# Image stage of a fused embedding kernel: strided products a set later, diagonals loaded, convolutions in strips, VectorE's nine taps unit by unit

## The chip, the cores and the metric

The kernel runs on one core of a Trainium2 chip. The metric is the device time of one execution in microseconds; the time of a kernel is the median of its runs.

## The reference

The model embeds 64 images of 3 x 84 x 84 and 64 texts of 32 tokens, joins them to 57 tokens of 192 numbers each, and passes these through attention and a mixture of experts. The change touches the image branch alone (all in fp32, cut from the reference):

```python
x = gelu(bn(conv(x, w0, 1, 1), s0, b0))                      # 3 -> 12 channels, 3x3
xr = x in 7 x 7 regions of 12 x 12 pixels, each with its own weights
y = gelu(bn(conv(xr, wdw, 1, 1, groups=G * G * C), sdw, bdw)) # depthwise 3x3, zero padding per region
y = bn(conv(y, wpw, 1, 0, groups=G * G), spw, bpw)            # pointwise per region
x = gelu(y + xr)
x = gelu(bn(conv(x, w1, 4, 0), s1, b1))                       # 4x4, stride 4 -> 48 channels, 21 x 21
x = gelu(bn(conv(x, w2, 2, 0), s2, b2))                       # 2x2, stride 2 -> 10 x 10
x = bn(conv(x, w3, 2, 0), s3, b3)                             # 2x2, stride 2 -> 192 channels, 5 x 5 = 25 tokens
```

## The kernel before

`build_program` runs five stages one after the other: image, text, attention, routing, experts. Each stage is a block that all engines leave together; inside it every engine has its own instruction list, written out in Python in the order in which it runs, and semaphores tie the lists together. No scheduler reorders anything.

The image stage (`image_stage`, L1103) works on 10 sets of 5 regions. On the 128 partitions lie two halves of 60 rows (5 regions x 12 channels), one for each half of the images; a set has 4 units of 8 images a half. For each set:

- *conv0*: TensorE, three matmuls of shifted rows for each of four quadrants, twice (L1331, 24 matmuls a unit); ScalarE takes the two results with a GELU into `y0` (L1441), which has two buffers, one for even sets and one for odd.
- *depthwise*: units 0 to 2 on VectorE (L1535 to L1544): nine taps, a first one that multiplies (L1540, TENSOR_SCALAR) and eight that multiply and accumulate (L1543, SCALAR_TENSOR_TENSOR) into one of `ACCS` = 4 accumulators `acc`. The loops stand so that tap k runs for the three units before tap k+1. ScalarE's `gelu_depthwise` (L1449) reads an accumulator into `y1` and so frees it. Unit 3 (`PE_UNIT`) is done on TensorE, as nine products with diagonal matrices `diag` (`depthwise`, L1342, 36 matmuls for each of two halves j). GpSimd builds the nine diagonals of a set by multiplying an identity with the taps (L1311).
- *pointwise*: TensorE (L1365 and the residual, L1373) into `y2`; ScalarE's `make_taps` (L1469, four instructions) gathers them with GELU into `taps`, sorted by the 16 places of the stride-4 convolution.
- *strided products*, `conv1`: units 0 and 1 are half b = 0, units 2 and 3 half b = 1. SP stores a half of `taps` to DRAM (`store_taps`, L1252) and loads it back as columns (`load_cols`, L1260, which waits until the store has landed); TensorE multiplies them (L1383, 8 matmuls), ScalarE takes the result with GELU into `z1` (`take_conv1`, L1485).

The results of conv0, depthwise, and conv1 go through `ring`, two buffers of PSUM that TensorE fills and ScalarE empties in one common order (`enter_ring` numbers the uses).

The loops of TensorE and ScalarE run over s from 0 to 10. Pass s does the depthwise and pointwise products of set s - 1 between the conv0 of set s + 1. `conv1(s - 2, 1)` comes after the first diagonal half of a pass, and `conv1(s - 1, 0)` at the end of the pass that made its taps:

```python
for s in range(SETS + 1):
    if s >= 1: depthwise(s - 1, 0)
    if s >= 2: conv1(s - 2, 1)
    for i in range(UNITS):
        if s >= 1:
            if i == 2: depthwise(s - 1, 1)
            pointwise(s - 1, i)
        if s + 1 < SETS: conv0(s + 1, i)
    if s >= 1: conv1(s - 1, 0)
```

ScalarE's list has the same shape; `gelu_depthwise(s - 1, 0)` and `(s - 1, 1)` stand at the head of a pass, `(s - 1, 2)` after the first unit. SP's list of a pass loads the inputs of conv0 (`load_x`, L1247), stores taps, loads columns, and swaps a unit's halves (`swap`, L1267), each waiting in order.

When all sets are done, conv2 (L1414) runs over eight blocks of eight images, 4 matmuls each on the whole array, then conv3 (L1427) for 16 groups; VectorE scales and shifts the tokens (L1551, L1553) and SP stores them (L1300). Then the text stage begins with a load on SP (L140). In that stage `convolve` (L378 to L383) has three VectorE instructions in a chain: L378 writes `conv`, L380 waits for it and accumulates, L383 waits for L380 and accumulates.

## Time and profile before

| | us |
|---|---|
| runs shown: lowest, median, highest | 2318.05, 2325.55, 2340.95 |
| the profiled execution | 2334.22 |
| its span | 2332.4 |
| busy in the span: TensorE (matmul) | 1974.0 (85%) |
| VectorE | 1110.4 (48%) |
| ScalarE | 931.9 (40%) |
| GpSimd | 524.7 (22%) |
| first load of the text stage, the image stage's end | 556.61 |

In the rows PE is TensorE's matmuls, PEld its weight loads, DVE VectorE, ACT ScalarE, POOL GpSimd, SPq the DMAs that SP issues. Times are us from the span's start unless marked ns. PEclk is the granted TensorE clock as a share of 2.4 GHz. A timeline row merges neighbours of one line (x24 is 24 instructions); what stands in brackets is how long the engine was idle before and who released it.

### The profile page before, as it was taken

How to read it: one execution, taken by the hardware profiler on the slowest of the kernel's cores; microseconds unless marked ns; L12 is line 12 of the kernel's file. 1: busy time of each engine (PE TensorE's matmuls, PEld its weight loads, DVE VectorE, ACT ScalarE, POOL GpSimd, SP SyncE). 2: the span in 40 equal slices, each digit the busy share in tenths (PEclk: the TensorE clock that was granted, in tenths of full speed). 3: DMA queues.
4: the chain of work that ended last, by engine and by line, in shares of the span. 5: the costliest groups of instructions: out<-in, count | busy, mean ns of one | idle time of the engine just before them, and what ended most of it. 6: DMA issues, size and time to landing. Idle time of an engine off the chain costs nothing. (4 is left out here: it accounts for less than half of the span.)

```text
span 2332.4 us, 41348 instructions
## 1 busy us (share of the span) xinstructions
PE 1974.0 (85%) x14530; PEld 1515.5 (65%) x14530; DVE 1110.4 (48%) x2191; ACT 931.9 (40%) x1795; POOL 524.7 (22%) x414
## 2 busy tenths in 40 slices
PE   8887888765999999648999999999999635989888
PEld 4454455333445454337888888888898535979888
DVE  6976677703666666524444444444444340112111
ACT  2544444331323232154655555565554212323232
POOL 1333222202100100001222222222222372222223
PEclk9898889787999999868999999999999656999899
DMA  5566656532000000132222222222222123542432
GB/s 126 131 156 160 164 123 158 140 96 63 11 19 13 6 13 6 23 124 70 65 66 68 70 62 61 70 71 60 68 64 62 35 73 85 125 108 48 107 78 42
DMA packets 141265, 180.19 MB, mean 77 GB/s; under 512 B 15596, under 2 KB 113904, under 8 KB 138594
## 3 DMA queue, kind: packets, MB, share of 16 engines
q1 hardware_dynamic: 126022, 164.86, 26.5%
q0 software_dynamic: 15104, 13.58, 3.7%
q8 instruction: 74, 1.21, 0.2%
q14 instruction: 65, 0.53, 0.1%
HBM read 169.77 MB, written 63.08 MB: 100 GB/s over the span
## 5 line engine op out<-in xcount | busy, mean ns | idle before, releaser
L1543 DVE SCALAR_TENSOR_TENSOR img_sb_acc<-img_sb_y,img_sb_par,img_sb_acc 128x1152 f32<-128x1152 f32 x240 | 319.8, 1412 | 0.0
L2007 PE MATMUL moe_ps_up_ps<-moe_sb_xT,moe_sb_up_w 96*128 96x128 f32 x1536 | 204.0, 295 | 38.1 <-DMA moe_sb_up_b<-in_up_b 37.2
L730 POOL TENSOR_TENSOR att_sb_v_rows<-att_sb_v_rows,att_sb_v_b 114x768 f32<-114x768 f32 x64 | 117.2, 1831 | 512.1 <-DMA att_sb_v_rows<-v_dram 512.1
L2007 PEld LDWEIGHTS moe_ps_up_ps<-moe_sb_xT,moe_sb_up_w 96*128 96x128 f32 x1536 | 198.2, 209 | 44.2 <-issue 38.7
L2054 ACT ACTIVATE moe_sb_hidden<-moe_ps_up_ps,moe_sb_up_b 128x128 f32<-128x128 f32 x384 | 113.7, 367 | 251.6 <-PE moe_ps_up_ps L2007 251.6
L902 ACT ACTIVATE att_sb_big<-att_ps_ring_ps,att_sb_qk_b 128x228 f32<-128x228 f32 x256 | 169.3, 697 | 91.4 <-PE att_ps_ring_ps L781 91.2
L781 PE MATMUL att_ps_ring_ps<-att_sb_xnT_high,att_sb_qkv_w_high 128*128 128x228 f32 x768 | 194.8, 278 | 0.0
L781 PE MATMUL att_ps_ring_ps<-att_sb_xnT_high,att_sb_qkv_w_low 128*128 128x228 f32 x768 | 176.8, 312 | 17.5 <-ACT att_sb_big L902 7.3
L255 PE MATMUL txt_ps_ring_ps<-txt_sb_xnT,txt_sb_in_w 96*96 96x512 f32 x384 | 179.6, 614 | 11.3 <-DVE txt_sb_conv L383 9.3
L1311 POOL TENSOR_TENSOR img_sb_diag<-img_sb_eye,img_sb_par 128x576 f32<-128x576 f32 x10 | 118.3, 11829 | 289.3 <-PE img_ps_ring L1342 289.3
L1383 PE MATMUL img_ps_ring<-img_sb_cols,img_sb_w 96*64 96x360 f32 x320 | 91.2, 744 | 90.6 <-DMA img_sb_cols<-img_taps_dram 90.6
L1981 POOL DMA_INDIRECT out_dram<-moe_sb_result,moe_sb_x x64 | 98.9, 1545 | 290.7 <-DVE moe_sb_result L2081 205.9
L1331 PE MATMUL img_ps_ring<-img_sb_x,img_sb_w 45*64 45x288 f32 x1920 | 146.1, 458 | 6.5 <-DMA img_sb_sb<-in_img_sb 6.5
L781 PEld LDWEIGHTS att_ps_ring_ps<-att_sb_xnT_high,att_sb_qkv_w_high 128*128 128x128 f32 x768 | 150.5, 196 | 0.0
L255 PEld LDWEIGHTS txt_ps_ring_ps<-txt_sb_xnT,txt_sb_in_w 96*96 96x96 f32 x384 | 62.1, 168 | 125.7 <-issue 88.5
L781 PEld LDWEIGHTS att_ps_ring_ps<-att_sb_xnT_high,att_sb_qkv_w_low 128*128 128x128 f32 x768 | 119.6, 194 | 36.1 <-ACT att_sb_big L902 15.2
L2066 DVE COPY moe_sb_xT<-moe_ps_turned_ps 96x256 f32<-96x256 f32 x64 | 26.9, 420 | 232.6 <-PE moe_ps_turned_ps L1995 232.6
L2018 PE MATMUL moe_ps_down_ps<-moe_sb_down,moe_sb_hidden 128*128 128x192 f32 x768 | 136.7, 328 | 0.4 <-ACT moe_sb_hidden L2054 0.4
L821 PE MATMUL att_ps_out_ps<-att_sb_probsT,att_sb_v_rows 114*128 114x114 f32 (+1 forms) x1024 | 130.6, 275 | 5.1 <-DVE att_sb_probsT L1013 5.1
L1331 PEld LDWEIGHTS img_ps_ring<-img_sb_x,img_sb_w 45*64 45x64 f32 x1920 | 91.3, 151 | 55.2 <-issue 22.2
L821 PEld LDWEIGHTS att_ps_out_ps<-att_sb_probsT,att_sb_v_rows 114*128 114x128 f32 (+1 forms) x1024 | 115.0, 164 | 18.3 <-DVE att_sb_probsT L1013 6.2
L267 PE MATMUL txt_ps_ring_ps<-txt_sb_ssm,txt_sb_dt_w 96*96 96x512 f32 x288 | 126.2, 592 | 0.0
(180 smaller groups left out, 3727.5 us busy)
## 6 DMA issues: line engine op xcount, KB each, us to landing
moe_sb_down<-in_down_w SPq DMA_DIRECT2D x64, 672.0 KB
moe_sb_up_w<-in_up_w SPq DMA_DIRECT2D x64, 576.0 KB
v_dram<-att_sb_v_tok SPq DMA_DIRECT2D x96, 228.0 KB
att_sb_v_rows<-v_dram SPq DMA_DIRECT2D x64, 342.0 KB
img_taps_dram<-img_sb_taps SPq DMA_DIRECT2D x40, 540.0 KB, 6.8
img_sb_cols<-img_taps_dram SPq DMA_DIRECT2D x40, 540.0 KB, 6.5
img_sb_x<-in_img_x SPq DMA_DIRECT2D x80, 236.2 KB, 4.3
img_sb_y_swapped<-img_sb_y SPq DMA_DIRECT2D x20, 341.7 KB, 8.7
```

The lines of the kernel that those rows point to most:

```text
L255: mm = pe.matmul(ring_ps[:, (g * (IN + C) + k) % 4, :], in_w[:, h, k * HALF:(k + 1) * HALF], xnT[:, h, :], start=(h == 0), stop=(h == 1))
L267: mm = pe.matmul(ring_ps[:, (g_now * (IN + C) + IN + m) % 4, :], dt_w[:, c, m * HALF:(m + 1) * HALF], ssm[:, g % 2, c, :], start=(c == 0), ...
L730: pool.tensor_tensor(v_rows[:, j % 2], v_rows[:, j % 2], v_b[:], ALU.add).then_inc(v_ready, 1)
L781: mm = pe.matmul(slot[:, 0:GT], w[:, h, blk, :], x, start=(n == 0), stop=(n == 4))
L821: mm = pe.matmul(out_ps[0:(BIG, SMALL)[h], h, p * PAIR:(p + 1) * PAIR], v_rows[:, j % 2, p, features], probsT[:, p, :], start=True, stop=True)
L902: act.activation(wide[:, 2 * cp + third, :], slot, ACT.Identity, bias=qk_b[:, blk:blk + 1]).then_inc(ring_read, 1)
L1311: pool.tensor_tensor(diag[:, s % 2], eye[:].unsqueeze(1).to_broadcast([128, 9, 64]), par[:, s, P_DW:P_DW + 9].unsqueeze(2).to_broadcast([1 ...
L1331: mm = pe.matmul(out[full_half(c), h, 0:2 * RPX], w0[64 * h:64 * h + IN_ROWS, dx, :], rows[:, :, dx:dx + REG], start=(dx == 0), stop=(dx = ...
L1543: done = dve.scalar_tensor_tensor(out, src, w, out, ALU.mult, ALU.add)
L2007: mm = pe.matmul(up_ps[:, (i % 2) * 2 + b, (m - b * HB) * SLOT:(m - b * HB + 1) * SLOT], up_w[:, i % 2, h, m * 128:(m + 1) * 128], xT[:, i ...
L2018: mm = pe.matmul(down_ps[:, i % 2, 0:D], hidden[:, i % 2, m, :], down[:, i % 2, m * D:(m + 1) * D], start=(m == 0), stop=(m == FB - 1))
L2054: act.activation(hidden[:, i % 2, m, :], up_ps[:, (i % 2) * 2 + m // HB, (m % HB) * SLOT:(m % HB + 1) * SLOT], ACT.Gelu, bias=up_b[:, i % ...
```

## The change

Strided products: `conv1(s - 2, 0)` moves from the end of pass s - 1 to the head of pass s, where `conv1(s - 2, 1)` was; that one moves to the middle of the pass, after the second diagonal half. Diagonals: GpSimd's multiplications go; the host lays the diagonals of each set out (`img_diag`), and SP loads them (`load_diag`) at the end of a pass, two sets ahead at first and one set ahead then. Convolutions: conv2 and conv3 work on five strips, one for each row of output tokens, in quarters of the array; three strips run in passes 4 to 8 as soon as the rows of `z1` are there, two after the last set. conv3's scale is multiplied into its weights at the start by GpSimd and its shift enters through a row of ones, so ScalarE's copy (`take_conv3`) replaces VectorE's two instructions, and each strip is stored when it is done. VectorE: the loop over units is now outside the loop over taps, and `ACCS` is 5. After the last set the order of TensorE and ScalarE is written out by hand.

```diff
-    ACCS = 4
+    ACCS = 5
...
+    LATE = 3
+    STRIP = OUT_X * BATCH // 4
+    CONV2_AFTER = {4: 0, 6: 1, 7: 2}
+    CONV2_SET = [2, 4, 5, 8, 9]
...
+            def load_diag(s):
+                if s >= 2:
+                    sp.wait_ge(ring_filled, ring_at["dw", s - 2, 1] + 1)
+                sp.dma_start(diag[:, s % 2], io["img_diag"][s]).then_inc(diag_loaded[s % 2], 16)
+
+            def store_tokens(k):
+                sp.wait_ge(ring_emptied, ring_at["conv3", k] + 1)
...
+                if 2 <= s + 1 < SETS:
+                    load_diag(s + 1)
+                if s - 1 in CONV2_AFTER:
+                    store_tokens(CONV2_AFTER[s - 1])
...
-            for s in range(SETS):
-                if s >= 2:
-                    pool.wait_ge(ring_filled, ring_at["dw", s - 2, 1] + 1)
-                pool.tensor_tensor(diag[:, s % 2], eye[:].unsqueeze(1).to_broadcast([128, 9, 64]),
...
+            def conv2(k):
+                pe.wait_ge(ring_emptied, ring_at["conv1", CONV2_SET[k], 1] + 1)
+                out = enter("conv2", k)
+                z = z1[:].rearrange("p f (y x) -> p y f x", x=KEPT)
+                for t in range(4):
+                    for a, c in QUADS:
+                        y = 4 * k + t // 2
+                        mm = pe.matmul(out[full_half(c), a, 0:4 * STRIP], w2[full_half(a), t, :],
+                                       z[full_half(a), y:y + 3:2, 16 * c:16 * c + 16, t % 2:t % 2 + 19:2], start=(t == 0), stop=(t == 3))
+                mm.then_inc(ring_filled, 1)
+
+            def conv3(k):
+                pe.wait_ge(ring_emptied, ring_at["conv2", k] + 1)
+                out = enter("conv3", k)
+                for a in range(2):
+                    for t in range(4):
+                        for c in range(2):
+                            mm = pe.matmul(out[0:STRIP, c, a * D:(a + 1) * D], z2[full_half(c), t, a * STRIP:(a + 1) * STRIP],
+                                           w3[full_half(c), t, :], start=(t == 0), stop=(t == 3))
+                mm.then_inc(ring_filled, 1)
...
-            for s in range(SETS + 1):
+            for s in range(SETS):
                 if s >= 1:
                     depthwise(s - 1, 0)
                 if s >= 2:
-                    conv1(s - 2, 1)
+                    conv1(s - 2, 0)
+                if s - 1 in CONV2_AFTER:
+                    conv3(CONV2_AFTER[s - 1])
                 for i in range(UNITS):
+                    if s >= 1 and i == 2:
+                        depthwise(s - 1, 1)
+                        if s >= 2:
+                            conv1(s - 2, 1)
                     if s >= 1:
-                        if i == 2:
-                            depthwise(s - 1, 1)
                         pointwise(s - 1, i)
                     if s + 1 < SETS:
                         conv0(s + 1, i)
-                if s >= 1:
-                    conv1(s - 1, 0)
-            conv1(SETS - 1, 1)
...
+                if s in CONV2_AFTER:
+                    conv2(CONV2_AFTER[s])
+            depthwise(LAST, 0)
+            depthwise(LAST, 1)
+            pointwise(LAST, PE_UNIT)
+            conv1(LAST - 1, 0)
+            pointwise(LAST, 0)
+            pointwise(LAST, 1)
+            conv1(LAST - 1, 1)
+            pointwise(LAST, 2)
+            conv2(LATE)
+            conv1(LAST, 0)
+            conv3(LATE)
+            conv1(LAST, 1)
+            conv2(LATE + 1)
+            conv3(LATE + 1)
...
-            for s in range(SETS):
+            dve.wait_ge(par_loaded, 16 * 5)
+            for m in range(PE_UNIT * SETS):
+                s, i = divmod(m, PE_UNIT)
+                out = acc[:, m % ACCS, :].rearrange("p (n c) -> p n c", c=REG)
                 for k, (ky, kx) in enumerate(ORDER):
-                    for i in range(PE_UNIT):
...
+                    else:
+                        dve.wait_ge(dw_tap, 8 * m + k)
+                        done = dve.scalar_tensor_tensor(out, src, w, out, ALU.mult, ALU.add)
+                    done.then_inc(dw_tap if k < 8 else dw_done, 1)
```

VectorE's list at the start of the image stage, with what each row waits for, first of the kernel before (set 0 and the head of sets 1 and 2; `img_dw_tap` counts finished taps, `img_y1_ready` freed accumulators):

```order
L1540 TENSOR_SCALAR img_sb_acc<-img_sb_y0,img_sb_par 128x1152 [waits img_ring_emptied,img_par_loaded]
L1540 TENSOR_SCALAR img_sb_acc<-img_sb_y0,img_sb_par 128x1152 [waits img_ring_emptied] x2
L1543 SCALAR_TENSOR_TENSOR img_sb_acc<-img_sb_y0,img_sb_par,img_sb_acc 128x1152 [waits img_dw_tap] x24
L1540 TENSOR_SCALAR img_sb_acc<-img_sb_y0,img_sb_par 128x1152 [waits img_ring_emptied]
L1540 TENSOR_SCALAR img_sb_acc<-img_sb_y0,img_sb_par 128x1152 [waits img_y1_ready,img_ring_emptied] x2
```

and of the changed kernel, units 0 and 1 and the head of unit 2:

```order
L1604 TENSOR_SCALAR img_sb_acc<-img_sb_y0,img_sb_par 128x1152 [waits img_ring_emptied,img_par_loaded]
L1607 SCALAR_TENSOR_TENSOR img_sb_acc<-img_sb_y0,img_sb_par,img_sb_acc 128x1152 [waits img_dw_tap] x8
L1604 TENSOR_SCALAR img_sb_acc<-img_sb_y0,img_sb_par 128x1152 [waits img_ring_emptied]
L1607 SCALAR_TENSOR_TENSOR img_sb_acc<-img_sb_y0,img_sb_par,img_sb_acc 128x1152 [waits img_dw_tap] x8
L1604 TENSOR_SCALAR img_sb_acc<-img_sb_y0,img_sb_par 128x1152 [waits img_ring_emptied]
```

Three first taps and 24 accumulating ones have become one and eight, three times. All accumulating taps waited for a count of taps before, too; the tap that this count names stood three rows back and is now the row just ahead.

TensorE's list where one pass ends and the next begins (the fourth unit's conv0 with `img_sb_w0`, then the next set's first diagonal half with `img_sb_diag`, the strided products with `img_sb_cols`, and the first unit's pointwise with its residual and conv0), before:

```order
L1331 MATMUL img_ps_ring<-img_sb_x,img_sb_w0 64x288 x24
L1383 MATMUL img_ps_ring<-img_sb_cols,img_sb_w1 64x5x24x3 x8
L1342 MATMUL img_ps_ring<-img_sb_y0,img_sb_diag 64x288 x36
L1383 MATMUL img_ps_ring<-img_sb_cols,img_sb_w1 64x5x24x3 x8
L1365 MATMUL img_ps_y2<-img_sb_y1,img_sb_pw_w 64x72x4 x4
```

and of the changed kernel:

```order
L1356 MATMUL img_ps_ring<-img_sb_x,img_sb_w0 64x288 x24
L1367 MATMUL img_ps_ring<-img_sb_y0,img_sb_diag 64x288 x36
L1408 MATMUL img_ps_ring<-img_sb_cols,img_sb_w1 64x5x24x3 x8
L1390 MATMUL img_ps_y2<-img_sb_y1,img_sb_pw_w 64x72x4 x4
L1398 MATMUL img_ps_y2<-img_sb_y0,img_sb_eye 64x72x4 x4
```

The product that stood at the end of the pass is gone from there; the one after the diagonal half is now half 0 of the set before, and half 1 follows the second diagonal half, in the middle of the pass.

SP's list at the end of pass 5 of the changed kernel (columns of half 0, swap, store of half 1, an input, columns of half 1, then the new rows). Before, the last load of columns was followed at once by the next pass's inputs:

```order
L1275 DMA img_sb_cols<-img_taps_dram 96x10x144 [waits img_ring_filled,img_taps_stored_0]
...
L1282 DMA img_sb_y0_swapped<-img_sb_y0 60x1458 [waits img_pw_done,img_ring_emptied]
...
L1267 DMA img_taps_dram<-img_sb_taps 60x2304 [waits img_taps_ready]
...
L1262 DMA img_sb_x<-in_img_x 45x1344 [waits img_ring_filled]
...
L1275 DMA img_sb_cols<-img_taps_dram 96x10x144 [waits img_ring_filled,img_taps_stored_1]
L1275 DMA img_sb_cols<-img_taps_dram 96x10x144
L1287 DMA img_sb_diag<-in_img_diag 128x576 [waits img_ring_filled]
L1294 DMA h_dram<-img_sb_tok 16x5x192 [waits img_ring_emptied]
L1294 DMA h_dram<-img_sb_tok 16x5x192 x3
L1262 DMA img_sb_x<-in_img_x 45x1344 [waits img_ring_filled]
```

Two kinds of DMA have been put between the columns of half 1 and the next inputs: the diagonals in each pass, the tokens of a strip in three.

## Rows read from the trace of the kernel before

**Rows 1.** Table of stretches: busy us (x instructions) per engine, clock, DMA share, GB/s.
```profile
52.70:461.30 408.60, 328.09 (x4248) 195.63 (x4242) 313.40 (x247) 183.60 (x302) 116.00 (x8) 0.87 0.60 146
```

**Rows 2.** Waits up to 555 us: engine, line, releaser: us in total, times, longest.
```profile
DVE img_sb_acc L1540 <- ACT img_sb_y L1449: 95.2, 17, 11.7
PE img_ps_ring L1383 <- DMA img_sb_cols<-img_taps_dram: 90.6, 20, 6.2
...
PEld img_ps_ring L1342 <- POOL img_sb_diag L1311: 1.1, 1, 1.1
```

**Rows 3.** Timeline at one set boundary: start us, us, engine, line, [idle before <-releaser].
```profile
221.46 0.94 SPq L1260 DMA_DIRECT2D img_sb_cols<-img_taps_dram  x2
...
231.62 5.07 PE L1383 MATMUL img_ps_ring<-img_sb_cols,img_sb_w 96*64 96x360 f32 x16 [6.21 <-DMA img_sb_cols<-img_taps_dram]
...
237.86 1.34 ACT L1449 ACTIVATE img_sb_y<-img_sb_acc,img_sb_par 128x1152 f32<-128x1152 f32 x1
...
239.31 0.82 DVE L1540 TENSOR_SCALAR img_sb_acc<-img_sb_y,img_sb_par 128x1152 f32<-128x1152 f32 x1 [11.74 <-ACT img_sb_y L1449]
...
245.01 31.98 DVE L1543 SCALAR_TENSOR_TENSOR img_sb_acc<-img_sb_y,img_sb_par,img_sb_acc 128x1152 f32<-128x1152 f32 x24
```

**Rows 4.** Timeline of VectorE: first tap, then the accumulating taps of sets 1 and 9.
```profile
13.61 1.61 DVE L1540 TENSOR_SCALAR img_sb_acc<-img_sb_y,img_sb_par 128x1152 f32<-128x1152 f32 x1 [6.68 <-ACT img_sb_y L1441]
...
60.85 31.98 DVE L1543 SCALAR_TENSOR_TENSOR img_sb_acc<-img_sb_y,img_sb_par,img_sb_acc 128x1152 f32<-128x1152 f32 x24
...
429.28 31.98 DVE L1543 SCALAR_TENSOR_TENSOR img_sb_acc<-img_sb_y,img_sb_par,img_sb_acc 128x1152 f32<-128x1152 f32 x24
```

**Rows 5.** Timeline of VectorE in the text stage: a dependent chain, then an independent instruction.
```profile
601.89 0.73 DVE L380 SCALAR_TENSOR_TENSOR txt_sb_conv<-txt_ps_ring_ps,txt_sb_taps,txt_sb_conv 96x496 f32<-96x496 f32 x1
602.66 0.73 DVE L383 SCALAR_TENSOR_TENSOR txt_sb_conv<-txt_ps_ring_ps,txt_sb_taps,txt_sb_conv 96x496 f32<-96x496 f32 x1
603.31 0.74 DVE L378 TENSOR_SCALAR txt_sb_conv<-txt_ps_ring_ps,txt_sb_taps 96x512 f32<-96x512 f32 x1
```

**Rows 6.** Timeline of TensorE's weight loads inside a set, at full pace.
```profile
205.88 0.43 PEld L1365 LDWEIGHTS img_ps_y<-img_sb_y,img_sb_pw_w 60*64 60x64 f32 x8
...
207.87 2.84 PEld L1331 LDWEIGHTS img_ps_ring<-img_sb_x,img_sb_w 45*64 45x64 f32 x48
...
210.87 4.22 PEld L1342 LDWEIGHTS img_ps_ring<-img_sb_y,img_sb_diag 60*64 60x64 f32 x72 [0.16 <-ACT img_sb_y L1441]
```

**Rows 7.** Table of stretches: granted clock (PEclk) inside a set, around a wait, at the end.
```profile
205.88:215.18 9.30, 9.30 (x157) 6.14 (x153) 9.30 (x8) 5.32 (x9) 0.00 (x0) 1.00 0.57 124
...
231.00:238.00 7.00, 6.38 (x28) 2.51 (x32) 0.00 (x0) 1.26 (x3) 0.00 (x0) 0.50 0.87 275
...
516.00:530.00 14.00, 13.99 (x40) 7.61 (x41) 0.00 (x0) 4.69 (x8) 0.00 (x0) 1.00 0.00 0
```

**Rows 8.** Timeline of the image stage's end and the text stage's first load.
```profile
484.32 1.68 ACT L1469 ACTIVATE img_sb_taps<-img_ps_y,img_sb_par 128x288 f32<-128x288 f32 x4 [1.12 <-PE img_ps_y L1373]
...
492.15 0.93 SPq L1260 DMA_DIRECT2D img_sb_cols<-img_taps_dram  x2
...
500.30 4.71 PE L1383 MATMUL img_ps_ring<-img_sb_cols,img_sb_w 96*64 96x360 f32 x16 [5.66 <-DMA img_sb_cols<-img_taps_dram]
...
503.03 0.93 SPq L1260 DMA_DIRECT2D img_sb_cols<-img_taps_dram  x2
...
510.06 4.95 PE L1383 MATMUL img_ps_ring<-img_sb_cols,img_sb_w 96*64 96x360 f32 x16 [5.05 <-DMA img_sb_cols<-img_taps_dram]
...
538.49 12.59 PE L1427 MATMUL img_ps_y<-img_sb_w,img_sb_taps 64*100 64x192 f32 x128
...
551.51 0.36 DVE L1553 TENSOR_TENSOR img_sb_y<-img_sb_acc,img_sb_sb 100x192 f32<-100x192 f32 x1
556.61 0.37 SPq L140 DMA_DIRECT2D txt_sb_idx<-in_txt_idx  x1
```

**Rows 9.** Page, part 5: one accumulating tap.
```profile
L1543 DVE SCALAR_TENSOR_TENSOR img_sb_acc<-img_sb_y,img_sb_par,img_sb_acc 128x1152 f32<-128x1152 f32 x240 | 319.8, 1412 | 0.0
```

More of the change, by code:

```diff
@@ L1138, in image_stage @@
                     enter_ring("conv0", s + 1, i, j)
-        if s >= 1:
-            enter_ring("conv1", s - 1, 0)
-    enter_ring("conv1", SETS - 1, 1)
-    def pw_at(s, i):
-        return UNITS * s + i
+        if s in CONV2_AFTER:
+            enter_ring("conv2", CONV2_AFTER[s])
+    for j in range(2):
+        enter_ring("dw", LAST, j)
+    for i in (PE_UNIT, 0, 1, 2):
+        enter_pw(LAST, i)
+    for use in (("conv1", LAST - 1, 0), ("conv1", LAST - 1, 1), ("conv2", LATE), ("conv1", LAST, 0), ("conv3", LATE),
+                ("conv1", LAST, 1), ("conv2", LATE + 1), ("conv3", LATE + 1)):
+        enter_ring(*use)
     with ExitStack() as ctx:
@@ L1389, in _ @@
                 conv0(0, i)
-            pe.wait_ge(const_loaded, 16 * 6)
-            for s in range(SETS + 1):
+            pe.wait_ge(const_loaded, 16 * 5)
+            for s in range(SETS):
                 if s >= 1:
@@ L1487, in take_conv1, with take_conv2, take_conv3 @@
                 last.then_inc(ring_emptied, 1)
+            def take_conv2(k):
+                act.wait_ge(ring_filled, ring_at["conv2", k] + 1)
+                for a in range(2):
+                    src = ring[:, ring_at["conv2", k] % 2, a, 0:4 * STRIP].rearrange("p (d n e) -> p d n e", d=2, e=2)
+                    dst = z2[:, :, a * STRIP:(a + 1) * STRIP].rearrange("p (d e) n -> p d n e", d=2)
+                    last = act.activation(dst, src, ACT.Gelu, scale=sb2[:, 0:1], bias=sb2[:, 1:2])
+                last.then_inc(ring_emptied, 1)
+            def take_conv3(k):
+                act.wait_ge(ring_filled, ring_at["conv3", k] + 1)
+                if 1 <= k <= LATE:
+                    act.wait_ge(h_stored, 16 * 4 * k)
+                act.activation(tok(k).rearrange("p c a d -> p c (a d)"), ring[0:STRIP, ring_at["conv3", k] % 2, :, 0:2 * D],
+                               ACT.Identity).then_inc(ring_emptied, 1)
             act.wait_ge(conv0_weights_loaded, 32)
@@ L1493, in _ @@
             act.wait_ge(odd_pads_set, 1)
-            act.wait_ge(par_loaded, 48)
-            act.wait_ge(const_loaded, 16 * 6)
-            for s in range(SETS + 1):
+            act.wait_ge(par_loaded, 16 * 5)
+            act.wait_ge(const_loaded, 16 * 5)
+            for s in range(SETS):
                 if s >= 1:
@@ L1546, in _ @@
[L1546 to L1553 removed]
+                    w = par[:, s, P_DW + 3 * ky + kx:P_DW + 3 * ky + kx + 1]
@@ L2196, in _layouts @@
         pw[1, :, own, :, own] = spw[None, :, r]
-    out["img_pw"] = pw.transpose(1, 2, 0, 3, 4).reshape(128, 2, SETS, 64)
+    out["img_pw"], out["img_pw_scale"] = pw.reshape(2, 128, SETS, 64)
+    diag = np.zeros((SETS, 2, 64, 9, 64), f)
+    for lane in range(LANES):
+        diag[:, :, lane, :, lane] = par[:, None, lane, :9]
+    out["img_diag"] = diag.reshape(SETS, 128, 9, 64)
     out["img_eye"] = on_lanes(np.eye(LANES, 64, dtype=f))
```

203 lines of the change are left out of this document (96 added, 107 removed).

## The prediction

> **What bounds the kernel now.** The table of stretches comes first: in the 408.6 us that hold the sets' inner loop VectorE is busy 313.4 us, TensorE 328.1 and ScalarE 183.6, so no engine fills the stage [rows 1]. The text stage issues its first load at 556.61 us [rows 8], and up to there the image stage has the core to itself: what it loses or gains moves the whole span. Then the waits: TensorE stands 90.6 us in 20 waits before the strided products (L1383), for the gathered columns that have just been on a round trip through DRAM; VectorE stands 95.2 us in 17 waits before the first tap of a unit (L1540), for the GELU that frees an accumulator [rows 2]. The timeline of one set boundary shows that these are one wait. The columns' load is issued at 221.46, the product that needs them starts at 231.62, ScalarE takes its results in order and so runs the next set's GELU only at 237.86, and VectorE goes on at 239.31 after 11.74 idle, with its long row of taps from 245.01 [rows 3]. The sets come 46.05 us apart ((429.28 - 60.85) / 8), while 24 taps take 31.98 and three first taps 0.82 each, 34.4 together [rows 3, 4]: 11.6 us of each set are VectorE waiting.
>
> **Products a set later.** The wait at the end of a set goes. The half 0 product now stands behind the next set's first diagonal half. Its columns are issued after the third unit's conv0; from there to the product the order leaves a pointwise (205.88 to 207.87, 1.99), a conv0 (3.00) and a diagonal half (4.22 and a gap, 4.3) [rows 6], less 0.9 for the input load issued ahead of the columns: 8.4 us, against the 10.2 that the load took in rows 3. So 1.8 us of the wait stay and the rest is covered. The half 1 product has most of a set.
>
> TensorE's own set at full pace: 4 x (1.99 + 3.00) + 2 x 4.3 + 2 x 2.6 = 33.8 us. The 2.6 is an estimate: the product took 5.07 us in a stretch whose granted clock was 0.50, 1.2 GHz, and the clock is 1.00, 2.4 GHz, where rows 6 come from (205.88 to 215.18) [rows 3, 7]. With the 1.8 it is 35.6.
>
> **Unit by unit.** Before, a tap's accumulator was written three taps earlier; now every one of the eight accumulating taps waits for the tap just before it. The image rows don't show such a wait, but the text stage has the same instruction in a chain: L380 to L383, dependent, start 0.77 us apart at 0.73 long, and L383 to the independent L378 only 0.65 [rows 5]. A dependent one thus starts 0.04 after the end, an independent one 0.08 before it. The image tap is 1.412 long and starts every 1.3325, the same 0.08 before the end although it is twice as long [rows 4, 9]; so I take the parts as independent of length, 0.12 per tap. A unit is 0.86 + 7 x 1.452 + 1.33 = 12.36 us, a set 37.1, thirty units 370.7. The bounds are nothing and, if the wait did grow with length, 0.23 per tap, 27 us more in all.
>
> What the Trainium skill says here speaks for the lower bound: VectorE: DVE Perf Modes, section "The DRAIN you can't avoid", has chained copies take the same time with a semaphore after each as with one at the end, and its rules advise to save operations, not semaphores. By it a set is 34.4 on VectorE. The chain in the text stage contradicts it for these instructions, 0.77 against 0.65, and I follow the chain.
>
> So VectorE becomes the bound, 37.1 against TensorE's 35.6, and ScalarE's 183.6 us in nearly nine sets leave it far below. Five accumulators let VectorE run ahead when ScalarE is late. It starts at 13.61, where it started before [rows 4], now runs on with unit 0 instead of waiting for units 1 and 2, and I find no later wait: conv0 is a whole set ahead of it. The first tap is 1.61 long instead of 0.82. Last tap: 13.6 + 0.8 + 370.7 = 385.1, against 429.28 + 31.98 = 461.3 [rows 4], a gain of 76.
>
> **Diagonals loaded.** GpSimd's ten multiplications were waited for once, 1.1 us [rows 2], so their removal gives nothing. In their place 0.3 MB a set (128 x 576 x 4 bytes) join 6.7 MB (146 GB/s over 46.05 us) in queues that are 0.60 busy [rows 1]. The load waits on SP for the diagonal half before last, and store_tokens for a strip's copy; behind both stand the next set's inputs and stores. Both have been released by then: the diagonal half ran before the half 1 columns' own wait, the copy is an early piece of the same pass. I take zero, from -1 to +5 for the whole stage. The added constants may hold the first tap up by a microsecond; the conv0 row ahead of it is unchanged.
>
> **Convolutions in strips and the end.** Before, 95.3 us passed from the last tap (461.3) to the text stage (556.61). Of these 13 are conv3 with VectorE's scaling (538.49 to 551.51), and conv2 stands ahead of it from 516 [rows 7, 8]. Three of five strips now run inside the sets; each adds 16 matmuls of 320 columns (at the pace of conv0, 24 of 288 in 3.00, an estimate of 2.2 us) and 16 of conv3 (13 / 4 = 3.3 us). Three strips are 16.5 us of TensorE in five sets, against 1.5 of room in each: TensorE may be 9 us late at the end, but the last loop pass has no conv0 (12 us), which takes it back. The end by itself, from 385.1: GELU 1.35 [rows 3] and taps 1.68 to 388.1; from there the store, and the load of the columns 6.15 later (484.32 + 1.68 to 492.15) at 394.3; load to product 8.15 (to 500.30), 402.5. Half 1's store is issued behind that load on SP, at 395.2; 6.15 and 7.0 (503.03 to 510.06) later, at 408.4, its product could start. TensorE: product 5.0 (slow, after a wait), to 407.5, fourth strip's conv3 3.3, second product 2.6, to 413.4; GELU 1.0, conv2 2.2, GELU 1.4, conv3 3.3 and the copy 1.2 to 422.5 (ScalarE's pieces are estimates between the 0.42 of 288 elements, 1.68 / 4, and the 1.34 of 1152); stores and the next stage's first issue 4.74 (551.87 to 556.61) to 427.3. All of the last pieces at half clock make it 438. I take 429, nearer to the fast end, because the clock came back here too: conv2's stretch from 516 has 1.00, right behind products that took 4.95 [rows 7, 8].
>
> **Sum.** 556.6 - 429 = 127.6 us, and nothing behind the image stage is touched. From the profiled execution, 2334.2 us (its span is 2332.4, 1.8 lie around it): 2206.6. It was 8.7 above the median of the runs, 2325.55, from which it is 2198. I forecast 2200.
>
> **Rivals.**
> 1. *TensorE and the columns are the bound* (0.15). For it: at 37.1 instead of 46.05 us a set the same bytes come faster, and if the 10.2 us stretch in proportion they are 12.7, a wait of 4.3. After the 6.21 us of idle ahead of 231.62 the clock stood at 0.50 for 7 us [rows 3, 7], 3.5 us of loss. A set is then 33.8 + 4.3 + 3.5 = 41.6, over seven sets 31 more, part taken back at the end: about 2225. Against it: a late TensorE has fewer waits elsewhere. TensorE: Matmul & The Clock Gate, section "HAM oscillation — how this bites in real kernels", of the Trainium skill warns of just this, bursts that start cold after each wait for a transfer; rows 7 agree for the long wait, and no row shows it for one of 2 us.
> 2. *The taps' wait costs nothing*, the rule above (0.08): VectorE needs 34.4, TensorE's 35.6 is the bound, 1.5 x 8 less: about 2190.
> 3. *The taps' wait grows with length* (0.03): 0.23 each, 27 more: 2227.
> 4. *The columns come so late that the stage is slower* (0.02). Place: the half 0 product at the head of a set, with everything on TensorE and ScalarE queued behind it. To eat 127.6 over 8 sets a set must be 53, that is a wait of 53 - 33.8 - 3.5 = 15.7, a load of 24 us; from there on the kernel is slower, at 26 us some 2340. For it: the queue gets fuller and SP issues everything in order. Against it: the longest such load here is 10.2.
>
> The forecast itself has 0.72, its own range 2185 to 2215. **Numbers.** The range of 8 in 10 takes in rival 2 with a low run, and rivals 1 and 3: 2182 to 2232. A measurement of this kernel tells about 1% from no change, 23 us; faster by more than that holds in all cases but rival 4: 0.97, same 0.01, slower 0.02.
>
> **What would show it.** Right: taps starting 1.45 us apart, VectorE busy without gaps from about 14 to 385 us, no wait before the strided products beyond 2 us inside the sets, the first text load near 429. Wrong: taps at 1.33 or over 1.5; gaps before first taps; a granted clock near 0.5 in each set; or a last tap after 400.

## The result, and the profile after

The changed kernel takes 2218.05 us (2216.40 to 2220.34); the kernel before, timed beside it, 2325.69. The ratio is 0.953, 95% interval 0.9481 to 0.9579. The profiled execution took 2219.54 us, its span is 2217.3, and the first load of the text stage is at 443.39 us where it was at 556.61 [rows 8]: the image stage gave 113.2 us.

```profile
443.39 0.37 SPq L140 DMA_DIRECT2D txt_sb_idx<-in_txt_idx  x1
```

The waits up to that load, as in rows 2:

```profile
PE img_ps_ring L1408 <- DMA img_sb_cols<-img_taps_dram: 14.4, 6, 6.8
ACT img_sb_tok L1540 <- DMA h_dram<-img_sb_tok: 11.7, 1, 11.7
PE img_ps_ring L1356 <- ACT img_sb_tok L1540: 7.4, 1, 7.4
DVE img_sb_acc L1604 <- ACT img_sb_y L1480: 6.6, 1, 6.6
```

The 90.6 us in 20 waits for columns are 14.4 in 6, and VectorE waits once, before its first tap. New is a wait of ScalarE, 11.7 us, for DMAs that store tokens.

VectorE's timeline, its first unit and its last (answers to rows 4; each x8 row is the eight accumulating taps of one unit):

```profile
13.52 2.48 DVE L1604 TENSOR_SCALAR img_sb_acc<-img_sb_y,img_sb_par 128x1152 f32<-128x1152 f32 x1 [6.59 <-ACT img_sb_y L1480]
16.04 11.60 DVE L1607 SCALAR_TENSOR_TENSOR img_sb_acc<-img_sb_y,img_sb_par,img_sb_acc 128x1152 f32<-128x1152 f32 x8
...
361.38 0.81 DVE L1604 TENSOR_SCALAR img_sb_acc<-img_sb_y,img_sb_par 128x1152 f32<-128x1152 f32 x1
...
373.74 0.82 DVE L1604 TENSOR_SCALAR img_sb_acc<-img_sb_y,img_sb_par 128x1152 f32<-128x1152 f32 x1
374.59 11.60 DVE L1607 SCALAR_TENSOR_TENSOR img_sb_acc<-img_sb_y,img_sb_par,img_sb_acc 128x1152 f32<-128x1152 f32 x8
```

A unit takes 12.36 us (373.74 - 361.38), the taps start (11.60 - 1.42) / 7 = 1.454 us apart, and the last tap ends at 386.19. TensorE's passes, each from one first diagonal half to the next (columns as in rows 1):

```profile
81.76:116.66 34.90, 33.93 (x500) 20.40 (x500) 34.09 (x27) 20.79 (x33) 0.00 (x0) 1.00 0.84 213
...
151.30:188.33 37.03, 36.17 (x533) 21.88 (x532) 36.19 (x28) 22.53 (x38) 0.00 (x0) 1.00 0.87 213
...
225.03:266.98 41.95, 39.00 (x532) 23.12 (x532) 41.00 (x32) 22.55 (x38) 0.00 (x0) 0.92 0.79 198
...
305.78:352.01 46.23, 38.81 (x533) 24.24 (x529) 45.18 (x35) 22.15 (x35) 0.00 (x0) 0.93 0.68 170
```

A pass without a strip is 34.9 us, one with a strip's conv2 37.0. The one from 225.03 has a conv2 too and takes 42.0: TensorE waits 2.95 us for columns there and then runs at a lower clock (granted 0.92 over the pass). The one from 305.78 has 46.2, of which TensorE is idle 7.4. Why shows in its timeline:

```profile
315.97 0.94 SPq L1275 DMA_DIRECT2D img_sb_cols<-img_taps_dram  x2
316.95 1.18 SPq L1287 DMA_DIRECT2D img_sb_diag<-in_img_diag  x1
318.17 3.17 SPq L1294 DMA_DIRECT2D h_dram<-img_sb_tok  x4
325.86 0.81 ACT L1540 ACTIVATE img_sb_tok<-img_ps_ring 80x768 f32<-80x768 f32 x1 [11.74 <-DMA h_dram<-img_sb_tok]
...
326.72 3.16 PE L1356 MATMUL img_ps_ring<-img_sb_x,img_sb_w 45*64 45x288 f32 x24 [7.42 <-ACT img_sb_tok L1540]
```

ScalarE wants to copy the third strip's tokens into the one buffer, `early_tok`. SP issues the stores of the second strip's, which lie there, only at the end of its own list for the pass before, which runs on into this one, behind the columns' load and the diagonals. ScalarE stands, the ring stays full, and TensorE stands behind it. At the end of the stage both are late and VectorE is not:

```profile
392.10 2.60 ACT L1488 ACTIVATE img_sb_y<-img_sb_acc,img_sb_par 128x1152 f32<-128x1152 f32 x2
...
397.49 1.41 ACT L1488 ACTIVATE img_sb_y<-img_sb_acc,img_sb_par 128x1152 f32<-128x1152 f32 x1
```

The last unit's GELU starts 11.3 us after VectorE was done with it.

### The profile page after: what moved, and what is told of

Its sections match the earlier page's. It is cut to its first block and busy times, and to the rows that moved or that the text cites. A ratio compares the mean times of both kernels' runs of the same rounds, so it can differ in the third digit from the quotient of the medians.

```text
span 2217.3 us, 41566 instructions
## 1 busy us (share of the span) xinstructions
PE 1926.3 (87%) x14658; PEld 1491.4 (67%) x14658; DVE 1120.2 (51%) x2159; ACT 930.2 (42%) x1794; POOL 407.0 (18%) x405
## 5 line engine op out<-in xcount | busy, mean ns | idle before, releaser
L1607 DVE SCALAR_TENSOR_TENSOR img_sb_acc<-img_sb_y,img_sb_par,img_sb_acc 128x1152 f32<-128x1152 f32 x240 | 340.5, 1419 | 8.4
L905 ACT ACTIVATE att_sb_small<-att_ps_ring_ps,att_sb_qk_b 64x228 f32<-64x228 f32 x128 | 88.0, 688 | 93.0 <-PE att_ps_ring_ps L781 91.3
L1022 DVE COPY att_sb_v_tok<-att_ps_v_ps 114x512 f32<-114x512 f32 x96 | 66.2, 689 | 119.8 <-PE att_ps_v_ps L790 119.8
```

The lines of the kernel that those rows point to most:

```text
L1607: done = dve.scalar_tensor_tensor(out, src, w, out, ALU.mult, ALU.add)
```

## The experiments

Ratios are to the kernel before in the same session (2333 to 2338 us there); "first load" is the text stage's, at the image stage's end.

**Tokens stored early.** SP issues the token stores after the pass's first stores of taps.

```diff
                 if s >= 1:
                     store_taps(s - 1, 0)
+                if s - 1 in CONV2_AFTER:
+                    store_tokens(CONV2_AFTER[s - 1])
                 load_x(at + 2)
...
-                if s - 1 in CONV2_AFTER:
-                    store_tokens(CONV2_AFTER[s - 1])
```

> The changed kernel with one edit: SyncE issues the stores of a strip's tokens right after the stores of the first taps of its pass and not at the pass's end. Theory (the 14 us that the image stage lost against the forecast come from the one wait of ScalarE for these stores, 11.7 us near 326 us, which put TensorE and ScalarE behind VectorE for good): that wait falls under 1 us, the first load of the text stage moves from 443.4 to 430 to 435, the median from 2218 to 2206 to 2211. Rival (VectorE or the columns would have held the passes up anyway): the first load stays at 440 or later, the median within 4 us of 2218.

Measured: 2210.04 us, ratio 0.9473 (0.9453 to 0.9493), first load at 432.51. ScalarE doesn't wait for a store any more, TensorE's pass from 306.92 is 36.6 us instead of 46.2, and the last GELU comes 2.7 us after the last tap (386.35):

```profile
306.92:343.55 36.63, 36.63 (x532) 22.71 (x528) 35.79 (x28) 22.18 (x35) 0.00 (x0) 1.00 0.88 216
```
```profile
389.03 1.41 ACT L1488 ACTIVATE img_sb_y<-img_sb_acc,img_sb_par 128x1152 f32<-128x1152 f32 x1
```
```profile
432.51 0.37 SPq L140 DMA_DIRECT2D txt_sb_idx<-in_txt_idx  x1
```

The theory holds: the one wait cost 10.9 us of the stage, and VectorE stands where it stood. The intervals of the two ratios, 0.9473 and 0.953, still overlap by 0.001, so that this version beats the changed kernel rests on the trace as much as on the times; the next run adds to it.

**VectorE back in the old order.** The changed kernel with the loop over taps outside again, five accumulators.

```diff
-            for m in range(PE_UNIT * SETS):
-                s, i = divmod(m, PE_UNIT)
...
+            for s in range(SETS):
                 for k, (ky, kx) in enumerate(ORDER):
...
+                    for i in range(PE_UNIT):
...
```

> The changed kernel with VectorE back in the old order (one tap of three units, then the next tap), still with five accumulators. Theory (the order costs VectorE 0.12 us a tap and frees it of ScalarE; TensorE's pass is the other bound): taps 1.33 us apart, VectorE busy 34.8 us a set, waits of 1 to 4 us a set before the third unit's first tap, median 2210 to 2230. Rival one (VectorE's pace alone set the time): 2.3 us a set less, 2195 or below. Rival two (VectorE's waits of before, 95.2 us, came from its order and not from the columns): waits over 5 us a set return, median 2250 or more.

Measured: 2221.68 us, 0.9527 (0.9506 to 0.9547), first load at 442.74: the time of the changed kernel. Taps come 1.33 us apart, a set takes VectorE 34.1 us, and what it gains it waits away, 24.5 us in 3 waits for GELUs:

```profile
357.70 31.98 DVE L1608 SCALAR_TENSOR_TENSOR img_sb_acc<-img_sb_y,img_sb_par,img_sb_acc 128x1152 f32<-128x1152 f32 x24
```

Its last tap ends at 389.68, 3.5 us later than unit by unit, and the first load doesn't come later. So this run shows that VectorE had slack, and not what an earlier last tap would give. ScalarE's wait of 11.7 us for the token stores is there too, and in the same session this kernel lies 11.6 us behind the one with early tokens, with intervals that don't overlap.

**VectorE's order alone**, in the kernel before, with the fifth accumulator (the edit above turned round).

> The kernel before with only VectorE's new order and the fifth accumulator. Theory (TensorE's two waits for columns set the pass, VectorE's waits only follow): the waits before the strided products stay near 90 us, passes near 45 us, median 2316 to 2328. Rival (VectorE's order is half of the gain): passes under 41 us, median 2285 or less.

Measured: 2332.93 us, 1.0004 (0.9989 to 1.0018).

```profile
PE img_ps_ring L1383 <- DMA img_sb_cols<-img_taps_dram: 88.0, 20, 6.6
DVE img_sb_acc L1539 <- ACT img_sb_y L1449: 30.2, 6, 6.5
DVE img_sb_acc L1539 <- ACT img_sb_y L1441: 27.6, 6, 6.3
```

VectorE's waits of these two kinds shrink from 110.9 us (95.2 for GELUs [rows 2] and 15.7 for conv0's results) to 58, in part since its taps got slower, and nothing moves: 88.0 us of waits for columns keep the pace. The time lies above the 2316 to 2328 us expected, as that of the kernel before does, timed beside it (2333.16). In the kernel before, VectorE's waits only followed.

**The products alone**, a set later, in the kernel before.

```diff
                 if s >= 2:
-                    conv1(s - 2, 1)
+                    conv1(s - 2, 0)
...
                         if i == 2:
                             depthwise(s - 1, 1)
+                            if s >= 2:
+                                conv1(s - 2, 1)
...
-                if s >= 1:
-                    conv1(s - 1, 0)
...
```

> The kernel before with only the strided products moved a set later; VectorE's old order with four accumulators, GpSimd's diagonals and the convolutions at the end stay. Theory (the columns' wait set the pass): waits before the products fall from 90.6 to under 25 us, passes of 36 to 38 us, the last tap near 385 to 395 instead of 461, median 2245 to 2265. Rival (VectorE's coupling to ScalarE by its order and four accumulators takes over): passes over 41 us, median 2290 or more.

Measured: 2267.14 us, 0.9723 (0.9701 to 0.9746), first load at 490.92, last tap at 404.5. The columns' waits fall to 17.2 us and 65.7 of the 113 us are here, but the last tap and the time come later than expected (385 to 395, 2245 to 2265); a wait has come in that neither side had named:

```profile
PE img_ps_ring L1343 <- POOL img_sb_diag L1312: 31.6, 4, 10.7
```
```profile
71.51 58.34 POOL L1312 TENSOR_TENSOR img_sb_diag<-img_sb_eye,img_sb_par 128x576 f32<-128x576 f32 x2 [57.62 <-PE img_ps_ring L1343]
```

Two builds of diagonals take 58.34 us. With VectorE's order alone (above) they were short:

```profile
120.42 1.15 POOL L1311 TENSOR_TENSOR img_sb_diag<-img_sb_eye,img_sb_par 128x576 f32<-128x576 f32 x1 [47.70 <-PE img_ps_ring L1342]
```

The two builds above end at 129.85, 2.1 us after VectorE came to a pause (126.19 + 1.54 = 127.73):

```profile
94.28 31.98 DVE L1546 SCALAR_TENSOR_TENSOR img_sb_acc<-img_sb_y,img_sb_par,img_sb_acc 128x1152 f32<-128x1152 f32 x24
126.19 1.54 DVE L1543 TENSOR_SCALAR img_sb_acc<-img_sb_y,img_sb_par 128x1152 f32<-128x1152 f32 x2
```

The kernel before has it too: there a build began at 120.26 and took 12.74, to 133.00, when VectorE's rows had gone on without a gap from 99.29 to 132.00.

```profile
120.26 12.74 POOL L1311 TENSOR_TENSOR img_sb_diag<-img_sb_eye,img_sb_par 128x576 f32<-128x576 f32 x1 [25.69 <-PE img_ps_ring L1342]
```
```profile
99.29 31.98 DVE L1543 SCALAR_TENSOR_TENSOR img_sb_acc<-img_sb_y,img_sb_par,img_sb_acc 128x1152 f32<-128x1152 f32 x24
131.19 0.81 DVE L1540 TENSOR_SCALAR img_sb_acc<-img_sb_y,img_sb_par 128x1152 f32<-128x1152 f32 x1
```

So a new theory: the build waits for a gap in VectorE's rows. The next two runs test it.

**GpSimd's diagonals in the changed kernel.**

```diff
-                if 2 <= s + 1 < SETS:
-                    load_diag(s + 1)
...
+            for s in range(SETS):
+                if s >= 2:
+                    pool.wait_ge(ring_filled, ring_at["dw", s - 2, 1] + 1)
+                pool.tensor_tensor(diag[:, s % 2], ...)
...
```

> The changed kernel with the diagonals built by GpSimd as before, not loaded. Theory (a build takes GpSimd 1 to 2.5 us where VectorE waits between its taps, as the builds of e3_unit_major_alone did, so it makes no difference here who brings the diagonals): no wait of TensorE for a diagonal above 1 us, first load of the text stage at 440 to 446 us, ratio to before 0.950 to 0.957. Rival (the builds take 14 us or more again and TensorE waits for them in a pass of 37 us): more than 10 us of such waits, ratio 0.959 or more.

Measured: 2220.43 us, 0.9498 (0.9472 to 0.9525), just under the 0.950 expected, first load at 442.84. No wait for a diagonal. A build takes 1.15 to 2.23 us and holds one tap of VectorE up:

```profile
140.22 1.21 POOL L1333 TENSOR_TENSOR img_sb_diag<-img_sb_eye,img_sb_par 128x576 f32<-128x576 f32 x1 [33.01 <-PE img_ps_ring L1364]
```
```profile
117.92 11.60 DVE L1604 SCALAR_TENSOR_TENSOR img_sb_acc<-img_sb_y,img_sb_par,img_sb_acc 128x1152 f32<-128x1152 f32 x8
130.28 12.37 DVE L1604 SCALAR_TENSOR_TENSOR img_sb_acc<-img_sb_y,img_sb_par,img_sb_acc 128x1152 f32<-128x1152 f32 x8
```

The unit that meets a build takes 0.77 us more; VectorE's last tap falls back from 386.2 to 394.1. The end doesn't move, which shows once more that VectorE had slack in the changed kernel, some 8 us at its last tap.

**The same with VectorE in the old order.**

> The kernel of e2_tap_major (changed, VectorE in the old order, five accumulators) with the diagonals built by GpSimd. Theory (while VectorE's taps follow each other without a gap a build doesn't end; it ends when VectorE pauses): builds of 25 to 56 us, waits of TensorE for diagonals of 20 to 45 us in all, first load of the text stage at 462 to 485 us against 442.7, ratio 0.961 to 0.972 against 0.9527. Rival (the waits for diagonals in e4_products_later_alone came from its four accumulators or its order of products): such waits under 5 us, ratio within 0.004 of 0.9527.

Measured: 2262.54 us, 0.9686 (0.9657 to 0.9714), first load at 483.91, 41 us behind the same kernel with loaded diagonals.

```profile
PE img_ps_ring L1364 <- POOL img_sb_diag L1333: 43.4, 1, 43.4
```
```profile
72.58 89.31 POOL L1333 TENSOR_TENSOR img_sb_diag<-img_sb_eye,img_sb_par 128x576 f32<-128x576 f32 x2 [54.83 <-PE img_ps_ring L1364]
```
```profile
59.59 31.99 DVE L1605 SCALAR_TENSOR_TENSOR img_sb_acc<-img_sb_y,img_sb_par,img_sb_acc 128x1152 f32<-128x1152 f32 x24
...
93.68 32.00 DVE L1605 SCALAR_TENSOR_TENSOR img_sb_acc<-img_sb_y,img_sb_par,img_sb_acc 128x1152 f32<-128x1152 f32 x24
...
127.77 32.00 DVE L1605 SCALAR_TENSOR_TENSOR img_sb_acc<-img_sb_y,img_sb_par,img_sb_acc 128x1152 f32<-128x1152 f32 x24
```

VectorE goes on without a gap to 159.77, the builds end at 161.89. The theory holds; all of the stall fell in one place, so these two builds took longer than the 56 us expected.

Four kernels now differ in nothing but the source of the diagonals and VectorE's order. Loaded and unit by unit, the first load is at 443.39, as shown at the start. The other three, loaded in the old order, built unit by unit, and built in the old order:

```profile
442.74 0.37 SPq L140 DMA_DIRECT2D txt_sb_idx<-in_txt_idx  x1
```
```profile
442.84 0.38 SPq L140 DMA_DIRECT2D txt_sb_idx<-in_txt_idx  x1
```
```profile
483.91 0.38 SPq L140 DMA_DIRECT2D txt_sb_idx<-in_txt_idx  x1
```

**Products and VectorE's order together**, in the kernel before; diagonals by GpSimd, conv2 and conv3 at the end.

> The kernel before with the products a set later and VectorE's new order with five accumulators; GpSimd's diagonals and the three convolutions at the end stay. Theory (these two parts make the whole gain of the loop, the strips the rest): builds of diagonals of 1 to 2.5 us, last tap at 385 to 392 us, first load of the text stage at 468 to 480, ratio 0.961 to 0.968; the strips are then worth 25 to 35 us. Rival (the strips take in the loop most of what they give at the end, since TensorE's pass is full there): last tap and products earlier, first load of the text stage before 462, ratio under 0.959.

Measured: 2244.82 us, 0.9606 (0.958 to 0.9632), first load at 463.82, last tap at 391.9, builds of 1.15 to 2.1 us. It lies between the two sides: the ratio is 0.0004 from the theory's range, the first load is nearer to the rival's (462) than to the theory's (468). 20.4 us are left to the changed kernel, 31.3 to the one with early tokens: that is what the strips with their new end, and the loaded diagonals beside them, give. The changed kernel with GpSimd's diagonals (442.84) parts the two: it differs from this one in the strips, the end and their constants alone, and is 21.0 us ahead. So the 113.2 us are 65.7 from the products, 27.1 from VectorE's order and fifth accumulator behind them (490.92 to 463.82), 21.0 from strips and end, and -0.6 from the loaded diagonals.

**The last set's order.** On the kernel with early tokens: the second stores ahead of the first columns' load, the last pointwise product ahead of `conv1(LAST - 1, 1)`.

```diff
+                if s == SETS:
+                    sp.wait_ge(cols_loaded[1], 32 * LAST)
+                    store_taps(s - 1, 1)
                 if s >= 1:
                     load_cols(s - 1, 0)
...
-            conv1(LAST - 1, 1)
             pointwise(LAST, 2)
+            conv1(LAST - 1, 1)
```

> The kernel of e1_tokens_stored_early with two moves in the last set: SyncE issues the stores of the second half's taps ahead of the loads of the first half's columns, and TensorE does the last unit's pointwise product ahead of the strided product of the set before. Theory (SyncE's wait for the first half's stores held the second stores back by 2 us on the chain that ends the stage, the product by 1 to 3): second stores at 396 to 399 us instead of 401.6, first load of the text stage at 427 to 430 instead of 432.5, ratio 0.944 to 0.9465. Rival (the earlier stores share the queue with the first half's and land no earlier): first load of the text stage at 431.5 or later.

Measured: 2213.49 us, 0.9470 (0.9444 to 0.9495), first load at 434.41: nothing gained. All four stores are now issued at 393.47 to 398.62, but the wait before the first product grew from 7.3 to 9.2 us. The rival's first load (431.5 or later) came true; which of the two moves lengthened the wait isn't shown.

**Two units at a time.** Early tokens, and VectorE alternates between two units.

```diff
-            for m in range(PE_UNIT * SETS):
-                s, i = divmod(m, PE_UNIT)
...
+            for p in range(PE_UNIT * SETS // 2):
                 for k, (ky, kx) in enumerate(ORDER):
+                    for n in range(2):
+                        m = 2 * p + n
+                        s, i = divmod(m, PE_UNIT)
...
```

> The kernel of e1_tokens_stored_early with VectorE doing two units at a time (a tap of the one, the same tap of the other), so that no tap waits for the tap just before it. Theory (TensorE's passes set the pace, VectorE only follows): taps 1.33 us apart, last tap 10 to 25 us earlier than 386, but TensorE's passes start where they did and the text stage's first load comes at 430 to 433.5 (432.5 without the edit), ratio 0.946 to 0.949. Rival (VectorE's last tap at 386 set the end): first load at 428 or earlier, ratio 0.9455 or less.

Measured: 2210.83 us, 0.9452 (0.9421 to 0.9484), first load at 429.72.

```profile
344.71 21.35 DVE L1609 SCALAR_TENSOR_TENSOR img_sb_acc<-img_sb_y,img_sb_par,img_sb_acc 128x1152 f32<-128x1152 f32 x16
```

VectorE is done at 366.06, 20.3 us sooner, and the end comes 2.8 us sooner, between the theory's 430 and the rival's 428; the ratio is on the rival's side, with an interval that holds both. The times can't tell this kernel from the one with early tokens (2210.04). Nor do the 2.8 us show that VectorE counts: TensorE's seven passes take 259.1 us instead of 261.0, and one pass more than accounts for it: it takes 38.47 instead of 41.63, with a granted clock of 1.00 instead of 0.92, for a product in it takes 2.64 us that took 5.07.

**GpSimd's diagonals with early tokens.**

> The kernel of e1_tokens_stored_early with GpSimd's diagonals instead of the loads. Theory (a build holds one tap of VectorE up by 0.8 us; ten builds put its last tap at 394, and with the tokens stored early ScalarE is ready for that tap at 388, so here the delay shows): first load of the text stage at 437 to 441 against 432.5, ratio 0.9495 to 0.953. Rival (VectorE has slack here as in the changed kernel): first load at 431 to 434, ratio within 0.002 of 0.9473.

Measured: 2216.95 us, 0.9481 (0.9451 to 0.9511), first load at 435.28. VectorE is 8 us later, and now ScalarE waits for it:

```profile
394.25 1.35 ACT L1485 ACTIVATE img_sb_y<-img_sb_acc,img_sb_par 128x1152 f32<-128x1152 f32 x1 [1.44 <-DVE img_sb_acc L1604]
```

The end moves by 2.8 us, less than the 5 to 8 expected; the ratio is the rival's (within 0.002 of 0.9473), the first load neither's, and the times' intervals overlap. The wait shown costs little: the taps behind that GELU start at 395.51, and the matmuls that they also need end at 395.11. What counts stands earlier. At 167.72 ScalarE waits 2.16 us for VectorE's taps, TensorE stands behind it and then runs slower:

```profile
171.44 6.29 PE L1364 MATMUL img_ps_ring<-img_sb_y,img_sb_diag 60*64 60x288 f32 x72 [1.93 <-ACT img_sb_y L1477]
```

That pass takes 41.34 us instead of 37.15 (granted clock 0.96), and the last set's first diagonal half starts 3.6 us later than with early tokens alone (373.42, 369.81). So VectorE stands just below the bound there: 8 us more on it hold TensorE up once, 20 us less give nothing that the times show.

**The third strip at the end**, in the wait for the last columns, on the kernel with early tokens; with two units at a time, and with unit by unit. The strip's tokens get a buffer of their own.

```diff
-    CONV2_AFTER = {4: 0, 6: 1, 7: 2}
+    CONV2_AFTER = {4: 0, 6: 1}
...
             pointwise(LAST, 2)
+            conv2(2)
+            conv3(2)
             conv2(LATE)
```

> The kernel of e9_early_pairs with the third strip of the second and third convolutions moved from the passes 7 and 8 into the wait for the last set's columns. Theory (TensorE's pass is the bound, 5.2 us of matmuls and ScalarE's two calls leave it, and the wait of 7 to 10 us for the columns holds them): first load of the text stage at 425 to 429, ratio 0.943 to 0.9455. Rival (the strip lengthens the chain at the end): first load at 432 or later.

> The same move of the third strip, with VectorE's taps unit by unit as in e1_tokens_stored_early. Theory (VectorE's last tap at 386 is then the bound, by the forecast's sum): first load of the text stage at 429.5 to 432, so 3 us or more behind e11_early_pairs_strip_late. Rival (VectorE's order doesn't count here either): the two within 1 us.

Measured: 2211.20 us, 0.9456 (0.9428 to 0.9484), first load at 431.97; and 2211.59 us, 0.9459 (0.9433 to 0.9485), first load at 430.67. By the times both rivals were right: no gain, and no difference between the two. By the first loads neither is met to the letter: the first kernel's is 0.03 us ahead of its rival's 432, and unit by unit, which the theory had 3 us behind, is 1.3 ahead. With two units at a time the passes are shorter, the last set's first stores of taps go out at 388.08 instead of 391.25, and it is given back at the end. With the strip late:

```profile
401.21 2.64 PE L1412 MATMUL img_ps_ring<-img_sb_cols,img_sb_w 96*64 96x360 f32 x16 [1.12 <-DMA img_sb_cols<-img_taps_dram]
...
412.09 5.07 PE L1412 MATMUL img_ps_ring<-img_sb_cols,img_sb_w 96*64 96x360 f32 x16 [5.48 <-DMA img_sb_cols<-img_taps_dram]
418.15 4.08 PE L1423 MATMUL img_ps_ring<-img_sb_z,img_sb_w 64*64 64x320 f32 x32 [0.99 <-ACT img_sb_z L1530]
```

And with the strip inside, VectorE doing two units at a time:

```profile
404.45 5.07 PE L1408 MATMUL img_ps_ring<-img_sb_cols,img_sb_w 96*64 96x360 f32 x16 [7.98 <-DMA img_sb_cols<-img_taps_dram]
...
414.00 2.64 PE L1408 MATMUL img_ps_ring<-img_sb_cols,img_sb_w 96*64 96x360 f32 x16 [1.25 <-DMA img_sb_cols<-img_taps_dram]
417.63 2.40 PE L1419 MATMUL img_ps_ring<-img_sb_z,img_sb_w 64*64 64x320 f32 x32 [0.99 <-ACT img_sb_z L1524]
```

The long wait, after which the product takes 5.07 instead of 2.64, has moved from the first product of the last set to the second, and what stands behind that one, conv2, is now slow too (4.08 instead of 2.40). From that product on (412.09 to 425.00) the granted clock is 0.63; with the strip inside it is 1.00 from the second product on (414.00 to 425.00).

## Why the prediction was right, and where it was off

The direction held, and the first half of the mechanism: the wait for columns set the pace, and it is gone. The second half, VectorE as the new bound, did not. The middle was 18 us too low: 2218 lies in the range of 8 in 10 (2182 to 2232), but above the forecast's own range (2185 to 2215) and nearer to rival 1's 2225.

- *Products a set later.* Right in the main. The wait for columns inside the sets is 0.7 to 1.0 us in three passes, 2.95 in one and nothing in the rest; 1.8 in each was forecast. TensorE's busy time in a plain pass is 33.93 us, 33.8 was forecast, and the product at full clock takes 2.64, 2.6 was forecast. 2.95 is beyond the 2 us that the forecast set itself, and the product behind that wait took 5.07: TensorE's pass has 41.95 us, 4.9 more than the other one with a conv2 and no conv3. This is rival 1's cost, in one pass and not in all. The prediction found no row that shows it for a wait of 2 us; the trace of before has two, 4.07 us behind a wait of 2.03 (at 244.05) and 3.43 behind 1.85 (at 417.48). That it is this part, and that VectorE's waits were its echo, is shown by the products alone (0.9723) and the order alone (1.0004).
- *Unit by unit.* Right in every number: 1.454 us from tap to tap (1.452), a unit 12.36 (12.36), the last tap at 386.19 (385.1). The 1.3325 is 31.98 / 24; from start to start it is (31.98 - 1.41) / 23 = 1.329, which changes nothing. The Trainium skill, VectorE: DVE Perf Modes, section "The DRAIN you can't avoid", has the semaphore between chained operations cost nothing; the same taps at 1.33 with three or two units interleaved and 1.454 in a chain say otherwise for these.
- *"So VectorE becomes the bound, 37.1 against TensorE's 35.6."* This step failed. In the changed kernel VectorE's last tap could come 7.9 us later (GpSimd's diagonals) without any effect, and with early tokens 20.3 us sooner without one that the times show; in those two kernels as they stand, no engine waits for VectorE before the text stage's first load. TensorE's passes are longer: from 81.76 to 352.01 they average 38.6 us, and with early tokens 37.3 (82.57 to 343.55, seven passes). Those without a strip take 34.6 to 35.2, close to the forecast's 35.6, but five of the seven have a strip's work in them and take 36.6 or more. The forecast counted the strips apart, and set VectorE's 37.1 against a pass without them.
- *"Both have been released by then: ... the copy is an early piece of the same pass."* This is where the 11 us went. The forecast asked whether SP would wait for ScalarE's copy. It didn't ask the reverse: the next copy waits for the stores, which stand last in SP's list, through one buffer. Early stores took 10.9 us off.
- *The strips' size.* conv2 took 2.3 us and conv3 2.8, with 2.2 and 3.3 forecast. That TensorE would make up for them in the last pass without conv0 came nearly true once the tokens' wait was gone: the last GELU then starts 2.7 us after VectorE's last tap, and 11.3 with the wait.
- *The end.* From the first half's last stores of taps to the text stage's load the forecast has 388.1 to 429, 40.9 us; the trace has 402.47 to 443.39, 40.9 us. That the two are equal is luck: the first product starts 12.9 us behind the stores (415.35) where 14.4 were forecast, and what follows takes 28.0 instead of 26.5. The whole miss lies ahead of the stores: 11.3 us until ScalarE takes the last unit, 1.1 of VectorE, and 2 more in which unit 1's taps, behind that GELU, wait for their matmuls on TensorE:

```profile
400.77 1.68 ACT L1508 ACTIVATE img_sb_taps<-img_ps_y,img_sb_par 128x288 f32<-128x288 f32 x4 [1.87 <-PE img_ps_y L1398]
```

- *The diagonals at nothing.* Right in the size, and by luck, for the reason wasn't seen. The forecast priced GpSimd's builds by the one wait of 1.1 us [rows 2]. The builds cost nothing here because VectorE's new order lets them through; with the products later and the old order they cost 41 us (first loads of 483.91 and 442.74). Loading them and the new order are two answers to one problem, and each alone is enough.
- *The sum.* From profiled execution to profiled execution the gain is 2334.2 - 2219.5 = 114.7 us, 127.6 were forecast; these 13 us are the image stage's (14.4 too little there, 1.5 gained elsewhere). The other 5 come from taking the profiled execution's 8.7 us above the median, before, as if it held for the changed kernel too; there it is 1.5.

## What to carry to other kernels

Where two engines wait in turn, ask which wait starts the other: take one away at a time, and the passive one shows itself by a ratio of 1.00. When work is cut into pieces that share a buffer, follow the buffer both ways, and look at where the store that frees it stands in its queue, not only at who fills it. When an engine's busy time per pass is close to another's, that doesn't make it the bound: VectorE's 37.1 us a set looked like the limit, and 20 us less of it gave nothing that the times show.

## What the runs showed of the hardware

GpSimd's multiplication on SBUF takes 1.15 us and did not end while VectorE's accumulating taps followed each other without a gap: 12.7 to 22.4 us in the kernel before, up to 58.3 for two with the products later, 89.3 for two in the old order with five accumulators. Each time one ended 1.0 us after VectorE's first pause, and the second of two 2.1. Gaps of a dependent chain, 1.454 us from tap to tap with taps of 1.42, were enough to let it in, and then it held VectorE up by 0.77 us. The Trainium skill, SBUF — State Buffer, section "SBUF: two separate sides", has the two engines share a port pair under a lock that is held for a whole instruction while the other fully blocks. These rows agree, and they show besides that a row of back-to-back instructions on VectorE keeps GpSimd out to its end, for over 80 us.

The clock fell behind short waits too, and not each time. After the waits of 5 to 11 us at the end the product took 4.4 to 5.07 us instead of 2.64, wherever in the order that wait was put. In the pass that starts at 225.03 in the changed kernel it took 5.07, with a granted clock of 0.50, after a wait of 2.95, and with early tokens after one of 2.33; with two units at a time it took 2.64, with a granted clock of 1.00, after one of 2.39. What decides that stays open. The first and the last of the three:

```profile
232.53 5.07 PE L1408 MATMUL img_ps_ring<-img_sb_cols,img_sb_w 96*64 96x360 f32 x16 [2.95 <-DMA img_sb_cols<-img_taps_dram]
```
```profile
234.54 2.64 PE L1408 MATMUL img_ps_ring<-img_sb_cols,img_sb_w 96*64 96x360 f32 x16 [2.39 <-DMA img_sb_cols<-img_taps_dram]
```
